# The end of a one-core GRU and feed-forward kernel: high products ahead of low ones, the scale in two halves

**Profile.** The page is one execution under the profiler, slowest core; times in us unless marked ns, Lnnn a source line. Parts: engine busy times, 40 slices in busy tenths (PEclk is TensorE's granted clock), DMA queues, the critical chain, the costliest instruction groups (busy, mean ns, idle before and its releaser), DMA issues.

```text
span 348.7 us, 5549 instructions
## 1 busy us (share of the span) xinstructions
PE 340.0 (98%) x2042; PEld 294.2 (84%) x2047; DVE 235.6 (68%) x449; ACT 222.9 (64%) x430; POOL 170.1 (49%) x146
## 2 busy tenths in 40 slices
PE   7899999999999999999999999999999999999996
PEld 3698888888888888888888889888888888888885
DVE  6688788899577655856667554875657545765754
ACT  4777787876766657465666656566565556666660
POOL 1011111266744447255354446444462555798793
PEclk9999999999999999999999999999999999999998
DMA  7990000026001000050001000010000000010101
GB/s 232 371 417 38 3 0 2 0 68 295 1 2 60 1 3 0 0 182 1 2 0 62 0 2 0 2 62 0 2 0 32 30 0 3 0 62 0 61 2 61
DMA packets 5715, 17.93 MB, mean 51 GB/s; under 512 B 436, under 2 KB 2356, under 8 KB 5176
## 3 DMA queue, kind: packets, MB, share of 16 engines
q1 hardware_dynamic: 5544, 17.45, 13.3%
q10 hardware_dynamic: 144, 0.13, 0.1%
HBM read 13.38 MB, written 4.19 MB: 50 GB/s over the span
## 4 chain that ended last, share of the span: by engine, by line
PE 85%; DVE 6%; ACT 3%; DMA 2%; issue 2%; SPq 1%; DVEq 0%
PE ps_ffn L904 29%; PE ps_out L942 16%; PE ps_rz L835 6%; PE ps_rz L840 6%; PE ps_rz L836 6%; PE ps_n L835 4%; PE ps_n L840 3%; PE ps_n L836 3%; PE ps_t L897 2%; PE ps_rz L904 2%; DMA x_ring<-in_L_ffn_w_gate_up_dram 2%; PE ps_ffn L835 1%; PE ps_ffn L840 1%; PE ps_ffn L836 1%; DVE zm_n L593 1%
## 5 line engine op out<-in xcount | busy, mean ns | idle before, releaser
L297 POOL TENSOR_TENSOR hid_lo<-work,hid_hi 128x512 fp32r<-128x512 f32 x63 | 83.1, 1319 | 103.7 <-ACT hid_hi L381 99.7
L904 PE MATMUL ps_ffn<-st_hi,wguT 128*128 128x512 f32 x236 | 93.6, 397 | 0.2 <-DVE work L610 0.2
L904 PE MATMUL ps_ffn<-st_lo,wguT 128*128 128x512 f32 x236 | 92.6, 392 | 0.0
L304 POOL TENSOR_TENSOR sq_sum<-sq_sum,work 128x512 f32<-128x512 f32 x55 | 73.2, 1330 | 1.1
L610 DVE TENSOR_TENSOR work<-work,ps_ffn 128x512 f32<-128x512 f32 x55 | 37.6, 683 | 31.5 <-ACT work L377 31.5
L381 ACT CAST hid_hi<-work 128x512 fp32r<-128x512 f32 x63 | 38.8, 616 | 22.9 <-DVE work L620 22.9
L904 PEld LDWEIGHTS ps_ffn<-st_hi,wguT 128*128 128x128 f32 x236 | 44.4, 188 | 8.3 <-DVE work L610 0.9
L904 PEld LDWEIGHTS ps_ffn<-st_lo,wguT 128*128 128x128 f32 x236 | 44.4, 188 | 7.4
L620 DVE TENSOR_TENSOR work<-work,ps_ffn 128x512 f32<-128x512 f32 x63 | 43.2, 685 | 4.7 <-PE ps_ffn L904 2.8
L942 PEld LDWEIGHTS ps_out<-wpT,hid_hi 128*128 128x128 f32 x240 | 35.7, 189 | 3.7
L352 ACT ACTIVATE rz<-ps_rz 128x512 f32<-128x512 f32 x24 | 14.3, 598 | 38.3 <-PE ps_rz L840 38.3
(11 more groups left out here) (179 smaller groups left out, 711.2 us busy)
## 6 DMA issues: line engine op xcount, KB each, us to landing
out_dram<-o_st SPq DMA_DIRECT2D x7, 512.0 KB, 2.6
xT_all<-in_x_dram SPq DMA_DIRECT2D x1, 3072.0 KB, 17.1
x_ring<-in_x_dram SPq DMA_DIRECT2D x1, 3072.0 KB, 10.0
x_ring<-in_L_ffn_w_gate_up_dram SPq DMA_DIRECT2D x4, 512.0 KB, 9.9
x_ring<-in_L_ffn_w_proj_dram SPq DMA_DIRECT2D x2, 512.0 KB, 10.3
x_ring<-in_x_dram SPq DMA_DIRECT2D x1, 1024.0 KB, 6.6
work<-in_L_cond_W_ih_dram SPq DMA_DIRECT2D x2, 384.0 KB, 4.4
work<-in_L_cond_W_hh_dram SPq DMA_DIRECT2D x2, 384.0 KB, 6.0
```

The lines of the kernel that those rows point to most:

```text
L297: nc.gpsimd.tensor_tensor(hid_lo[:, j % RING], hid[:, j % 2], f32(hid_hi[:, j % RING]), ALU.subtract).then_inc(hid_lo_ok, 1)
L304: nc.gpsimd.tensor_tensor(sq_sum[:], sq_sum[:], hid_sq[:, j % 2], ALU.add).then_inc(sq_added, 1)
L904: mm = pe.matmul(bank, w, group_state(part, G, k), start=(k == 0 and i == 0), stop=(k == KD - 1 and i == 1))
```

**Starting point.**

- median of 3 executions: 350.24 us (349.45 to 350.42)
- the profiled execution: 350.52 us, span 348.7 us
- mean granted TensorE clock: 0.995
- TensorE matmul busy: 340.0 us (98%), 2042 instructions
- VectorE busy: 235.6 us (68%)
- ScalarE busy: 222.9 us (64%)
- GpSimd busy: 170.1 us (49%)
- chain that ended last: PE 85%, DVE 6%, ACT 3%, DMA 2%

**Reference program.**

```python
# GRU cell, scanned over 32 steps
r = sigmoid(i_r + h_r); z = sigmoid(i_z + h_z); n = tanh(i_n + r * h_n)
h_new = (1.0 - z) * n + z * h
# feed-forward on every state
gate, up = split(einsum('bsd,hd->bsh', states, ternary_quant(w_gate_up)))
h = silu(gate) * up                                   # 1024 wide
hn = h * rsqrt(mean(h * h) + eps)                     # one scale per row
return x + einsum('bsh,dh->bsd', hn, ternary_quant(w_proj))
```

**Change tried.** It touches the last group alone. The down products of tile 6's and tile 7's high parts (H6, H7) are taken for all four steps ahead of the low ones (L0, L2). H6 goes ahead of the sums of squares, and the sum over tiles 0 to 6 (now T0 and T2) ahead of that of tile 7 (Ta and Tb). Steps 0 and 1 and steps 2 and 3 have their sums in different PSUM banks, a mean each and a power each. VectorE, not POOL, makes the low part of tile 5, ahead of its work on tile 7; POOL adds that tile's square there, and its low part of tile 6 comes after the sum that it adds it to.

```diff
--- before.py
+++ after.py
@@ -31,7 +31,7 @@
 PE_ALONE = ["G0", "C6", "U0", "G1", "U1", "C7", "G2", "U2", "S", "G3", "U3", "G4", "D0", "D1", "U4", "D2", "G5",
             "U5", "D3", "G6", "U6", "D4", "G7", "U7", "D5"]
 PE_END = ["G0", "C6", "U0", "G1", "U1", "C7", "G2", "U2", "S", "G3", "U3", "G4", "D0", "D1", "U4", "D2", "G5",
-          "U5", "D3", "G6", "U6", "D4", "Ga", "Ua", "Gb", "Ub", "D5", "Ta", "T6", "Tb", "E0", "E2"]
+          "U5", "D3", "G6", "U6", "D4", "Ga", "Ua", "Gb", "Ub", "D5", "H6", "T0", "T2", "Ta", "Tb", "H7", "L0", "L2"]
 
 
 def f32(ap):
@@ -203,6 +203,8 @@
             banks = (gate_bank(NG - 1, HT - 1), up_bank(NG - 1, HT - 1)) if half == "a" else (ps_n[:], ps_rz[:])
             return cols, banks[0][:, cols], banks[1][:, cols], HT * NG + (half == "b")
 
+        last_sq = (ps_sq[:, 0:2], up_bank(NG - 1, HT - 2)[:, 0:2])
+
         def state(parts, t):
             return parts[:, :, t % SR, :]
 
@@ -310,8 +312,12 @@
                     add_square(G, j)
                     low_part(G, j)
                     return
+                if n == NG * HT - 3:
+                    add_square(G, j)
+                    return
                 if n == NG * HT - 2:
                     add_square(G, j)
+                    pool.wait_ge(hid_lo_ok, n)
                     low_part(G, j)
                     return
                 low_part(G, j)
@@ -334,7 +340,10 @@
                     tile(G, j)
                     if alone and j == 0:
                         finish(G - 1)
-            finish(NG - 1)
+            for half in range(2):
+                pool.wait_ge(ms_ok, NG + half)
+                cols = slice(2 * half, 2 * half + 2)
+                nc.gpsimd.tensor_tensor(inv[:, cols], ms[:, cols], minus_half[:, cols], ALU.pow).then_inc(inv_ok, 1)
 
 
         @block.scalar
@@ -625,6 +634,11 @@
                 nc.vector.tensor_scalar(ms[:], ps_sq, 1.0 / H, EPS, ALU.mult,
                                         ALU.add).then_inc(ms_ok, 1)
 
+            def last_mean(half):
+                dve.wait_ge(sq_tok, NG + half)
+                nc.vector.tensor_scalar(ms[:, 2 * half:2 * half + 2], last_sq[half], 1.0 / H, EPS, ALU.mult,
+                                        ALU.add).then_inc(ms_ok, 1)
+
             def rows_out(G):
                 dve.wait_ge(down, G + 1)
                 dve.wait_ge(inv_ok, G + 1)
@@ -634,6 +648,7 @@
                 for s in range(GS):
                     if G == NG - 1 and s == 2:
                         dve.wait_ge(down, NG + 1)
+                        dve.wait_ge(inv_ok, NG + 1)
                     last = nc.vector.scalar_tensor_tensor(
                         out=o_st[:, s, :], in0=ps_out[:, s, :], scalar=inv[:, s:s + 1],
                         in1=x_ring[:, (GS * G + s) % XR, :], op0=ALU.mult, op1=ALU.add)
@@ -818,13 +833,18 @@
                     gated(G, j)
                     hidden(G, j)
 
+            dve.wait_ge(hid_hi_ok, HT * NG - 2)
+            dve.wait_ge(hid_lo_ok, HT * NG - 3)
+            nc.vector.tensor_tensor(hid_lo[:, 5 % RING], hid[:, 1], f32(hid_hi[:, 5 % RING]),
+                                    ALU.subtract).then_inc(hid_lo_ok, 1)
             last_gated("a")
             last_hidden("a")
             last_gated("b")
             last_hidden("b")
             last_lo("a")
+            last_mean(0)
             last_lo("b")
-            mean_square(NG - 1)
+            last_mean(1)
             rows_out(NG - 1)
 
 
@@ -1002,30 +1022,34 @@
                                    start=False, stop=part is hid_lo and j == HT - 1, skip_group_check=True)
                 return mm
 
-            def last_down(s):
-
-                steps = (s, s + 1)
+            def last_high(j):
+
+                for first in (0, 2):
+                    down_part(hid_hi, hid_hi_ok, j, (first, first + 1))
+
+            def last_low(s):
+
                 for j in (6, 7):
-                    down_part(hid_hi, hid_hi_ok, j, steps)
-                    mm = down_part(hid_lo, hid_lo_ok, j, steps)
+                    mm = down_part(hid_lo, hid_lo_ok, j, (s, s + 1))
                 mm.then_inc(down, 1)
 
             def last_squares(part):
 
-                if part == "a":
+
+                steps = (0, 1) if part in ("0", "a") else (2, 3)
+                first = part in ("0", "2")
+                if part == "0":
                     pe.wait_ge(ms_ok, NG - 1)
-                    pe.wait_ge(sq_last, 1)
-                elif part == "b":
-                    pe.wait_ge(sq_last, 2)
+                    pe.wait_ge(sq_added, 7 * NG - 1)
+                elif part == "2":
+                    pe.wait_ge(hid_ok, HT * NG - 1)
                 else:
-                    pe.wait_ge(sq_added, 7 * NG - 1)
-                squares = sq_sum[:] if part == "6" else hid_sq[:, 1]
-                for s in {"a": (0, 1), "b": (2, 3)}.get(part, range(GS)):
-                    mm = pe.matmul(ps_sq[:, s:s + 1], squares[:, s * P:(s + 1) * P], ones[:],
-                                   start=(s == 0 and part == "a"),
-                                   stop=part == "b" or (part == "6" and s < 2),
-                                   skip_group_check=True)
-                if part == "b":
+                    pe.wait_ge(sq_last, 1 if part == "a" else 2)
+                squares = sq_sum[:] if first else hid_sq[:, 1]
+                for s in steps:
+                    mm = pe.matmul(last_sq[s // 2][:, s % 2:s % 2 + 1], squares[:, s * P:(s + 1) * P], ones[:],
+                                   start=first and s % 2 == 0, stop=not first, skip_group_check=True)
+                if not first:
                     mm.then_inc(sq_tok, 1)
 
             def q_group_sums(u, halves=(0, 1)):
@@ -1041,8 +1065,10 @@
                 kind, which = item[0], item[1:]
                 if kind == "T":
                     last_squares(which)
-                elif kind == "E":
-                    last_down(int(which))
+                elif kind == "H":
+                    last_high(int(which))
+                elif kind == "L":
+                    last_low(int(which))
                 elif which in ("a", "b"):
                     last_product(which, "gate" if kind == "G" else "up")
                 elif kind == "G":
```

**After the run.** The edit hardly moved the run time (-0.23%).

The changed kernel takes 348.90 us (median of 20 executions, 348.51 to 349.28), against 349.79 us for the kernel before (20 executions, 348.79 to 350.42). The ratio is 0.9977, 95% interval 0.9970 to 0.9984: 0.8 us faster by that ratio, 0.9 us by the two medians. The median of the first three executions of before, 350.24 us, lay high in its own spread. That spread is the second finding: 1.6 us before, 0.8 us after.

A forecast was written before the change was run, and what follows sets the result against it. TensorE's down matmuls were taken to bound the end; four fewer behind the sums save 0.85 us, a later clock fall a little more, so rows start near 344.6 instead of 345.67: 1.05 us less, 349.2 us, range 348.6 to 350.1.

The forecast's parts named there:

- the clock: TensorE's granted clock near the end: taken to fall from 1.00 to 0.50 soon after the down matmuls begin at 342.16 us.
- the second power: Added on POOL, 1.02 us: two in a row from 342.3 end near 344.4 us, so the last two rows can't start before.
- within 0.3%: Outcome class of the whole kernel's time: within 0.3% of before, chance 0.43; faster by more 0.5, slower 0.07.
- a later fall: TensorE's clock at the down matmuls: if it falls later, a little more than 0.85 us is saved.
- the four matmuls taken from behind the sums: H6 moved ahead of the sums leaves twelve down matmuls of sixteen, saving 4 x 0.21 = 0.85 us.
- The start of the down matmuls: On TensorE after the sums of squares, which would end near 342.1 us as before.
- VectorE's low part of tile 5: Beside POOL in SBUF, where a half took 1.31 us: starts near 337.3, should end near 338.6 us.
- the way to no gain: VectorE's low part waits behind two POOL instructions, last tile 1.3 us later, TensorE waits for its squares: 350.5 us.
- The last tile's gate step: On the last tile, at 338.30 us before: 0.3 us late, for which the sums of tile 7 have slack.

**Why the prediction held in its number and missed on the clock and the second power.**

**The number.** 349.2 us was forecast with a range of 348.6 to 350.1, and 348.90 us was measured; 1.05 us of gain was forecast and 0.8 us measured (ratio 0.9977, 0.9970 to 0.9984), within 0.3%, which had been given a chance of 0.43. Part of the closeness is luck. The forecast set out from 350.24 us, and 20 executions of the kernel before put it at 349.79 us. And it reasoned on one execution whose clock had fallen: between that one (350.52 us) and the profiled one of the changed kernel (348.91 us) there are 1.6 us, not 1.05; the 0.8 us are an average over executions that lose the clock and others that don't.

**The main cause.** The gain has two parts. (1) In about half of its executions the kernel before runs some 3 to 6 us near its end at half the clock, and the changed kernel doesn't (an estimate from the means: 2 x 0.005 to 0.008 x 348 us): 27 of 56 executions of before, timed beside the experiments, had a mean granted clock of 0.995 or less, and none of the 31 of the changed kernel. In the profiled one of before the clock fell to 0.50 at 342.5 us, when the down matmuls had just begun, and the last row ended at 346.54 us, where it ended at 345.35 us (343.69 plus 1.66) in a kernel that differed only by four idle-filling matmuls ahead of the sums and kept its clock. The 27 took 349.90 us in the mean, the 29 others, whose clock held, 349.32, so they raise the mean of all 56 by 0.28 us (0.58 x 27/56). (2) With the clock held the end is shorter as well: 348.95 us in the mean for the changed kernel against 349.32, or 0.37 us. There the rows no longer wait for one power over all four steps, and with a power for each half and four matmuls fewer behind the sums they start earlier. The profiles agree: from the start of D5 to the first row it took 4.84 us in that kernel and 4.45 us in the changed one. Together (1) and (2) are 0.65 us; in the first comparison it was 0.8 us.

**Where the forecast went wrong: the clock.** It took the one profile of the kernel before, in which the clock was 0.50 (1.2 GHz) from 343 us on, as what every execution does and, apart from a later fall, the changed kernel would do too. So it priced the four matmuls taken from behind the sums at 0.21 us each, 0.85 us together. The start of the down matmuls it had right (near 342.1 us; 341.80, or 342.09 on the clock of the trace before). But in the changed kernel the clock stayed at 1.00 (2.4 GHz) up to the last matmul, and eight of them took 1.11 us together; four such matmuls in a row take 0.48 us, 0.12 each. At that clock the four are worth next to nothing by themselves: with only the order of the down products changed, the kernel took 349.27 us with every execution's clock held, level with the held executions of before (349.31 over both chips). The rows then wait 1.19 us for POOL's power, which starts only when all the sums are done.

**What holds the clock.** Four more matmuls of the same form set into TensorE's wait ahead of the sums, their result thrown away, were enough: 0 of 11 executions had a fallen clock (a mean of 0.995 or less), against 18 of 35 of the kernel before beside them. The 0.2 us that they cost over a held execution ate the gain in the median (349.43 us against 349.44; the means are 349.39 and 349.60). With the changed kernel's H6 put back behind the sums 6 of 12 fell, and those took 350.61 us against 349.19 for the rest. With H6 in front, but tile 5's low part back on POOL, 5 of 11 fell. The kernels that fall are the ones in which TensorE stood still ahead of the sums: 0.27 us for the squares of tile 7 in the kernel before, 0.31 and 0.44 us for POOL's sum in those two, 38 of 79 executions in all; in the four without a wait there (the changed kernel, it with one scale, before with the four added matmuls, before with the order alone), 0 of 65. The wait in the kernel before:

```profile
339.35 0.64 PE L942 MATMUL ps_out<-wpT,hid_lo 128*128 128x256 f32 x4
340.26 0.58 PE L1024 MATMUL ps_t<-ones,work 128*128 128x1 f32 x4 [0.27 <-ACT work L415]
```

Those three also have the longer stretch from the end of the last 256-column product to the start of the next, 2.2 us against 1.6 to 1.7, filled mostly with the one-column sums; whether the standstill or the length of that stretch decides was not tried apart. That only some executions of one kernel fall, with the same instructions in each, fits the Trainium skill, page "TensorE: Matmul & The Clock Gate", section "Part 1: The HAM clock gate", where the gate's windows run free of the kernel, so that one kernel shows other counts of slow matmuls at its start from run to run. The traces here show the two outcomes, and no run shows the windows.

**What the two halves of the scale give.** With one mean and one power in the changed kernel the rows wait for the power and start 0.28 us later, and it takes 349.21 us. With two halves the first is ready before the down products of steps 0 and 1, so the rows are released by TensorE at 343.03 us and run in one piece of 1.66 us. The forecast saw the second power as a new bound, two of 1.02 us in a row to 344.4 us; a power over half the columns took 0.76 us, the two ended at 343.25 (343.54 on the clock of the trace before), and no row waited for them. So this term was sized too large, and it bound nothing.

**The two parts need each other.** At a held clock the order alone brings 0.1 us (349.27 against 349.38 us for the held executions of before on the same chip), and nothing in the profiles, with 4.84 us from D5 to the first row as before; the two halves with H6 behind the sums bring 0.05 us (349.19 against 349.24). Both together, in the changed kernel, bring 0.4 us (349.00 against 349.38): each of the two releases the rows earlier only when the other no longer holds them. These are groups of 6 to 17 executions, each spread by 0.5 to 0.9 us, so the two small ones are not told from nothing.

**What VectorE's low part of tile 5 cost and gave.** This step was right but for 0.2 us: it started at the end of tile 6's hidden product and was forecast to end near 338.6 us; it took 1.55 us and ended at 338.50, or 338.8 on the clock of the trace before. It waited for the one POOL addition that was under way and not for a second POOL instruction, which would have been the way to no gain that the forecast named. A VectorE operation of that size with two inputs in SBUF took 0.69 us where POOL stood still (at 323.00 us in the trace before). The last tile's gate step came 0.4 us late and nothing waited for it. In return POOL's sum was ready when H6 ended. With that low part back on POOL TensorE waited 0.44 us and the kernel took 349.77 us, all of the gain gone: about 0.6 us in the held executions (349.63 against 349.00 for the changed kernel on another chip), the rest by falls. The Trainium skill, page "SBUF — State Buffer", section "SBUF: two separate sides", states an exclusive lock on a shared pair of ports: of a GpSimd operation that reads SBUF and a VectorE one with two inputs in SBUF, whichever starts first holds the pair for its whole instruction and the other stands still. This trace agrees: 1.01 of the 1.55 us had passed when POOL's addition ended, and 0.54 us were left.

**What stays open.** The mean clock of an execution doesn't tell where the fall lay: a profiled execution with 0.998 had it after the last matmul, and among the fallen ones of before those with 0.994 had a median of 349.49 and those with 0.995 one of 350.42 us. A mean of 0.994 is about 4.2 us at half (an estimate, 2 x 0.006 x 347.6 us), which could as well lie from 343.4 us to the end, behind most of the down matmuls. So some of the 27 may have lost nothing there; why a fall costs so differently is not shown, since each kernel has one profile. So the split of 0.28 and 0.37 us is one of groups by mean clock, not a count of slow matmuls, and the share of fallen executions may be another on another chip.

**To carry to other kernels.**

When a kernel's executions spread by more than the effect that is sought, list the granted clock of each before pricing any matmul: one profile shows only one of the outcomes. Products that are ready are well placed in TensorE's wait ahead of a stretch of one-column sums, both as work and, as here, to keep the clock. Taking matmuls from behind a join brings little until the other branch (here one power on POOL after all the sums) is cut as well. A low part may be moved to VectorE beside a busy GpSimd if one GpSimd instruction's length of delay is free there.

**What was not expected of the hardware.**

A wait of only 0.27 to 0.44 us, followed by 1.8 to 1.9 us of one-column matmuls in which the profile shows TensorE fully busy, came with a mean clock of 0.995 or less in 38 of 79 executions, and with 0.50 in the down matmuls of the three profiled executions with such a mean, after more than 300 us of dense work at 1.00. "PE busy 1.00" in a window is thus no sign that the clock is safe. And a POOL power over 128x2 values took 0.76 us where 128x4 took 1.02 us.
